# A graph-attention kernel: value operand partly made on GpSimd, a third mask place, and a tail shared by GpSimd and VectorE

## The diff under test

GpSimd makes the products and float16 high parts of groups 3 to 8 of the value operand; `rest` and `lower` stay where they were. From chunk 76 on m1 and m2 have three places each, the third in the first half of `h_own`, no longer read by then. The tail unpacks per batch (mostly two steps in one, 4 instructions of 512 words instead of 8 of 256) into four places, three of them m1, m2 and cmp, free after the last chunk. Of the sums after the last chunk, number 7 and the final ones of groups 2 to 7 go to VectorE, final ones 0 and 1 stay on GpSimd. Outputs have a place each instead of two in turn.

```diff
+EARLY_VALUES = 3
+UM_SLOTS = 4
+THIRD = NCH2 + CPB_B + 4
+POOL_FINALS = 2
...
+def mask_slot(c):
+    return c % 2 if c < THIRD else (c - THIRD + 2) % 3
...
+        third = h_own[:, 0:T // 2, :].rearrange("p t f -> p (t f)").bitcast(U8)
+        masks1 = [m1[:, 0, :], m1[:, 1, :], third[:, 0:CH]]
+        masks2 = [m2[:, 0, :], m2[:, 1, :], third[:, CH:2 * CH]]
...
@@ ScalarE, first block
-                if 2 <= c < CPB - CPX and c % CPX == 1:
-                    high(c // CPX + 2)
@@ VectorE, mask1
-                if c >= 2:
+                if c > THIRD:
+                    dve.wait_ge(S["mm_done"], c - 2)
+                elif c == THIRD:
+                    dve.wait_ge(S["post_done"], OB)
+                elif c >= 2:
                     dve.wait_ge(S["mm_done"], c - 1)
@@ VectorE, rest
-                    dve.wait_ge(S["hi_done"], 2 * n + s + 1)
+                    if n < EARLY_VALUES:
+                        dve.wait_ge(S["hi_done"], 2 * n + s + 1)
+                    else:
+                        dve.wait_ge(S["p_hi_done"], 2 * (n - EARLY_VALUES) + s + 1)
@@ VectorE, unpack
-                if d >= 2:
-                    dve.wait_ge(S["step_done"], d - 1)
+                if k >= UM_SLOTS:
+                    dve.wait_ge(S["step_done"], steps_to(k - UM_SLOTS))
+                elif k > 0:
+                    dve.wait_ge(S["mm_done"], NCH1)
+                    dve.wait_ge(S["pack_done"], len(PACKS))
@@ VectorE, chunks
-                if c == 2:
-                    value(3)
...
-                if c < CPB - 2 * CPX and c % CPX == 1:
-                    value(c // CPX + 3)
@@ VectorE, tail
-            for d in range(len(STEPS)):
-                unpack(d)
-                if d == F_STEP + 2:
+            for k in range(len(BATCHES)):
+                unpack(k)
+                if k == closes[0] + 2:
...
+                    combine(dve, GROUPS - 1, "v_comb_chain")
+                for r in range(POOL_FINALS, GROUPS):
+                    if k == closes[r] + UM_SLOTS:
+                        combine(dve, GROUPS + r, "v_comb_chain")
...
-            combine(dve, UNITS - 1)
@@ GpSimd, after h_mean
+            for n in range(EARLY_VALUES, len(VALUE_TILES)):
+                t0, te = VALUE_TILES[n]
+                ts = slice(t0, te)
+                pool.wait_ge(S["q_done"], 4)
+                pool.wait_ge(S["lo_done"], 2 * (n - 1))
+                for s, (qs, q0) in enumerate(((q1, q), (q1p, qp))):
+                    v = sums[:, n % 2, 0:te - t0, s, :]
+                    pool.tensor_tensor(v[:, :, 0:FO], h_own[:, ts, :], spread(qs[:, ts], te - t0), ALU.mult)\
+                        .then_inc(S["p_v_done"], 1)
+                    pool.tensor_copy(v[:, :, FO], qs[:, ts]).then_inc(S["p_v_done"], 1)
+                    pool.tensor_tensor(v[:, :, FO + 1], qs[:, ts], q0[:, ts], ALU.mult).then_inc(S["p_v_done"], 1)
+                for s in range(2):
+                    pool.wait_ge(S["p_v_done"], 6 * (n - EARLY_VALUES) + 3 * (s + 1))
+                    pool.tensor_copy(w1[:, t0:te, s, 0:W], sums[:, n % 2, 0:te - t0, s, :]).then_inc(S["p_hi_done"], 1)
```

More of the change, by code:

```diff
@@ L273, in build_program @@
                  pk[:, :, :, :].rearrange("p s b x -> p (s b x)").bitcast(F32)]
-        o_sb = edge[:, :, :].rearrange("p s c -> p (s c)").bitcast(F32)[:, 0:2 * UT * FO].rearrange(
-            "p (s t f) -> p s t f", s=2, f=FO)
+        o_sb = edge[:, :, :].rearrange("p s c -> p (s c)").bitcast(F32).rearrange("p (s t f) -> p s t f", s=GROUPS, f=FO)
+        third = h_own[:, 0:T // 2, :].rearrange("p t f -> p (t f)").bitcast(U8)
+        masks1 = [m1[:, 0, :], m1[:, 1, :], third[:, 0:CH]]
+        masks2 = [m2[:, 0, :], m2[:, 1, :], third[:, CH:2 * CH]]
+        unpacked = [um[:, :, :, :].rearrange("p s m x -> p (s m x)").rearrange("p (m x) -> p m x", m=4)]
+        unpacked += [v[:, :, :].rearrange("p s c -> p (s c)").rearrange("p (m x) -> p m x", m=4) for v in (m1, m2, cmp)]
         names = """const_done tr_done ht_done vdots_done f_sb a_in temp_in stats_done aggr_done ve_done seed_done rstd_chain nb_done relu_done own_done sum_done
-            dots_done f_first f1_ps f1_sb f1_out a_row_in gm_chain gm_ps sig_e coef_chain z_done exp_done q_done q2_done v_done hi_done res_done
+            dots_done f_first f1_ps f1_sb f1_out a_row_in gm_chain gm_ps sig_e coef_chain z_done exp_done q_done q2_done v_done hi_done p_v_done p_hi_done res_done
             lo_done h_red h_sum edge_done cmp_done act_cmp_done mask_done pack_chain pack_done mm_done half_done  sums_out
             post_chain post_done w2_done f_sum f_mean_done unpack_done step_done
-            taken_done added_done comb_chain comb_done end_chain end_done""".split()
+            taken_done added_done comb_chain v_comb_chain comb_done v_comb_done final_done v_final_done""".split()
         S = {n: sem(n) for n in names}
@@ L329, in unit_sums, with combined, combine @@
             return sums[:, n % 2, IT_B:IT, :, 0:FO], low[:, IT_B:IT, :, 0:FO]
-        def combine(eng, n):
+        def combined(n):
+            if n < GROUPS - 1:
+                return S["comb_done"], n + 1
+            if n == GROUPS - 1:
+                return S["v_comb_done"], 1
+            r = n - GROUPS
+            return (S["final_done"], r + 1) if r < POOL_FINALS else (S["v_final_done"], r - POOL_FINALS + 1)
+        steps_of = {"comb_chain": 0, "v_comb_chain": 0}
+        def combine(eng, n, chain):
             part, r = divmod(n, GROUPS)
@@ L338, in combine @@
             so, lo = unit_sums(n)
[L339 to L344, removed]
-            def then(op):
[L347 to L354, removed]
+            ts = slice(0, UT) if chain == "comb_chain" else slice(UT, 2 * UT)
+            ta, tb, cu, row = t1[:, ts, :], t2[:, ts, :], d1[:, ts], feat_own[:, r * UT:(r + 1) * UT, :]
+            def then(op):
+                steps_of[chain] += 1
+                op.then_inc(S[chain], 1)
+                eng.wait_ge(S[chain], steps_of[chain])
             if part == 0:
+                eng.wait_ge(S["post_done"], OB + r + 1)
                 then(eng.tensor_scalar(cu, ki[:, sl], nc3, c1, ALU.mult, ALU.add))
@@ L365, in combine @@
             else:
+                eng.wait_ge(*combined(r))
                 eng.wait_ge(S["f_mean_done"], 2)
@@ L376, in combine @@
             then(eng.tensor_tensor(ta, ta, tb, ALU.add))
[L377 to L387, removed]
+            then(eng.tensor_tensor(row if part == 0 else o_sb[:, r, :, :], row, ta, ALU.add))
+            eng.sem_inc(combined(n)[0], 1)
         POST_OPS = 40
@@ L435, in load_pk @@
                 if k >= LOAD_SLOTS:
-                    sp.wait_ge(S["unpack_done"], 4 * steps_to(k - LOAD_SLOTS))
+                    sp.wait_ge(S["unpack_done"], 4 * (k - LOAD_SLOTS + 1))
                 sp.dma_start(pk[:, slot, :, :].rearrange("p b x -> p (b x)"), pk_dram[r, g]).then_inc(pk_in[slot], 16)
@@ L445, in store_out @@
             def store_out(r):
[L446 to L450, removed]
+                sp.wait_ge(*combined(GROUPS + r))
+                sp.dma_start(out[:, r * UT:(r + 1) * UT, :], o_sb[:, r, :, :]).then_inc(o_out[r % 2], 16)
             half_x = XG // 2
@@ L619, in take_unit @@
                 if n >= 2:
-                    act.wait_ge(S["comb_done"], n - 1)
+                    act.wait_ge(*combined(n - 2))
                 for to, part, scale in zip(unit_sums(n), hop2_parts(n), (2.0, 2.0 / LO)):
@@ L779, in mask1 @@
                 dve.wait_ge(S["edge_done"], 2 * (c + 1))
-                if c >= 2:
+                if c > THIRD:
[3 more added lines that the diff above has]
+                elif c >= 2:
                     dve.wait_ge(S["mm_done"], c - 1)
-                dve.scalar_tensor_tensor(m1[:, c % 2, :].bitcast(U32), cmp[:, c % 2, :].bitcast(U32), MASK_BITS,
+                dve.scalar_tensor_tensor(masks1[mask_slot(c)].bitcast(U32), cmp[:, c % 2, :].bitcast(U32), MASK_BITS,
                                          edge[:, c % 2, :].bitcast(U32), ALU.bitwise_and, ALU.bitwise_and)\
@@ L787, in mask2 @@
                 dve.wait_ge(S["mask_done"], 2 * c + 1)
-                dve.scalar_tensor_tensor(m2[:, c % 2, :].bitcast(U32), edge[:, c % 2, :].bitcast(U32), MASK_BITS,
-                                         m1[:, c % 2, :].bitcast(U32), ALU.bitwise_and, ALU.bitwise_xor)\
+                dve.scalar_tensor_tensor(masks2[mask_slot(c)].bitcast(U32), edge[:, c % 2, :].bitcast(U32), MASK_BITS,
+                                         masks1[mask_slot(c)].bitcast(U32), ALU.bitwise_and, ALU.bitwise_xor)\
                     .then_inc(S["mask_done"], 1)
@@ L842, in pack @@
                 dve.wait_ge(S["mask_done"], 2 * c + 2)
-                m1a, m1b, m2a, m2b = (m[:, c % 2, :].bitcast(U32).rearrange("p (b i x) -> p b i x", b=2, i=2)[:, :, i, :]
-                                      for m in (m1, m2) for i in range(2))
```

(61 more changed lines are left out.)

## The program it belongs to

```python
h = relu(layernorm(x))
e = leaky_relu(h @ a[:F] + (h @ a[F:]).T, 0.2)       # 8192 x 8192
U = softmax(where(adj > 0, e, -9e15), axis=1)
prop_u = U @ h
rowsum = sum(U * 0.5 * U, axis=1)
feat = c2 * (prop_u - h*rowsum) + (1 - c2) * (h + prop_u - h*rowsum)
feat = soft_threshold(feat, 1e-6)
pu = U @ feat
out = c1 * (pu + (feat - c3*pu) * rowsum) + (1 - c1) * (c0 * (feat - c3*pu) + (1 - c0) * h0)
return x + out                                        # c = sigmoid(temp)
```

## Where the time went without the edit

| | us |
|---|---|
| time, median of 3 (1055.61 to 1057.69) | 1056.14 |
| the profiled execution's own time | 1056.37 |
| its span (slowest core; 1042.8 to 1054.8 over the cores) | 1054.8 |
| TensorE busy | 827.0 (78%) |
| VectorE busy | 854.2 (81%) |
| ScalarE busy | 757.5 (72%) |
| GpSimd busy | 533.3 (51%) |

### Profiler output for the unedited kernel

One profiled execution on the slowest core, in us unless ns is written; L12 is line 12 of the kernel. 1 busy time (PEld: TensorE's weight loads), 2 busy tenths in 40 slices (PEclk: granted clock), 3 DMA queues, 4 the chain that ended last, 5 costly groups with the idle time before them and its releaser, 6 DMA issues.

```text
span 1054.8 us, 31410 instructions; the slowest of 8 cores (1042.8 to 1054.8 us)
## 1 busy us (share of the span) xinstructions
PE 827.0 (78%) x12525; PEld 809.1 (77%) x12525; DVE 854.2 (81%) x1365; ACT 757.5 (72%) x719; POOL 533.3 (51%) x667
## 2 busy tenths in 40 slices
PE   3965677767767676767699889969889989999775
PEld 2865667667767666767699779969899989999764
DVE  6998999798689678978998999787978868684755
ACT  4877899867867786779687888868877777850001
POOL 2440000880285038403858686764848483664856
PEclk9999899989888987998999998989999999999998
DMA  9997299999999999999999999999999899921121
GB/s 269 318 338 240 77 319 343 323 325 342 344 325 327 341 346 313 345 327 341 293 331 319 323 324 329 302 325 306 339 307 302 311 294 316 304 105 46 38 86 37
DMA packets 49480, 296.45 MB, mean 281 GB/s; under 512 B 5750, under 2 KB 8886, under 8 KB 15670
## 3 DMA queue, kind: packets, MB, share of 16 engines
q1 hardware_dynamic: 49334, 294.45, 84.8%
HBM read 288.36 MB, written 6.06 MB: 279 GB/s over the span
## 4 chain that ended last, share of the span: by engine, by line
DMA 39%; PE 21%; DVE 13%; ACT 11%; issue 9%; POOL 6%; DVEq 0%; ACTq 0%; POOLq 0%; SPq 0%
DMA adjb<-adj 38%; ACT edge L539 8%; PE acc L997 5%; PE acc L995 5%; PE acc L971 5%; PE acc L973 5%; DVE m L788 3%; DVE m L782 3%; DVE cmp L773 2%; ACT cmp L531 1%; PE acc L944 1%; POOL sums L372 1%; DVE um L709 1%; POOL nodes L1066 1%; ACT w L582 1%
## 5 line engine op out<-in xcount | busy, mean ns | idle before, releaser
L995 PE MATMUL acc<-w,m 128*128 128x132 f16 x4096 | 542.7, 230 | 169.6 <-DVE m L788 159.5
L995 PEld LDWEIGHTS acc<-w,m 128*128 128x128 fp8e4 x4096 | 426.7, 104 | 182.2 <-issue 182.2
L997 PE MATMUL acc<-w,m 128*128 128x132 f16 x4096 | 543.0, 233 | 3.2 <-issue 3.2
L539 ACT ACTIVATE edge<-adjb 128x2048 uint8<-128x2048 f32 x248 | 468.7, 1908 | 105.4 <-DMA adjb<-adj 104.1
L997 PEld LDWEIGHTS acc<-w,m 128*128 128x128 fp8e4 x4096 | 417.3, 102 | 3.4 <-issue 3.4
L773 DVE TENSOR_SCALAR cmp<-f1row,nodes 128x512 uint8<-128x512 f32 (+1 forms) x512 | 347.2, 719 | 0.3 <-DVE small L801 0.2
L782 DVE SCALAR_TENSOR_TENSOR m<-cmp,edge 128x1024 uint32<-128x1024 uint32 x128 | 168.2, 1314 | 132.8 <-ACT edge L539 78.4
L531 ACT ACTIVATE cmp<-f1row,nodes 128x512 uint8<-128x512 f32 (+1 forms) x256 | 197.1, 821 | 45.3 <-DVE m L788 45.3
L1100 POOL TENSOR_TENSOR sums<-sums,low 128x528 f32<-128x528 f32 (+1 forms) x12 | 20.7, 1722 | 368.3 <-ACT low L607 368.3
L788 DVE SCALAR_TENSOR_TENSOR m<-edge,m 128x1024 uint32<-128x1024 uint32 x128 | 173.3, 1354 | 0.2
L973 PE MATMUL acc<-w,m 128*128 128x128 f16 x1472 | 169.5, 219 | 0.0
(11 more groups left out here) (156 smaller groups left out, 866.4 us busy)
## 6 DMA issues: line engine op xcount, KB each, us to landing
adjb<-adj SPq DMA_DIRECT2D x248, 1024.0 KB, 16.6
w<-x SPq DMA_DIRECT2D x7, 1024.0 KB, 18.0
mask_scratch<-pk SPq DMA_DIRECT2D x19, 256.0 KB, 18.6
pk<-mask_scratch SPq DMA_DIRECT2D x19, 256.0 KB, 2.7
w<-adj SPq DMA_DIRECT2D x4, 1024.0 KB, 20.1
feat_own<-adj SPq DMA_DIRECT2D x2, 1024.0 KB, 27.3
pk<-adj SPq DMA_DIRECT2D x2, 1024.0 KB, 27.5
f1row<-f_scratch SPq DMA_DIRECT2D x4, 512.0 KB, 11.3
```

The costliest lines, as they stand in the source:

```text
L539: act.activation(edge[:, c % 2, i % 2 * (CH // 2):(i % 2 + 1) * (CH // 2)], half_of(i), ACT.Relu, scale=CLASS_SCALE).then_inc(S["edge_done ...
L995: pe.matmul(acc[:, i, 0:2 * W], m1[:, c % 2, cs].bitcast(F8), w1[:, j, 0, :], start=first, stop=False, skip_group_check=True)
L997: last = pe.matmul(acc[:, i, 2 * W:4 * W], m2[:, c % 2, cs].bitcast(F8), w1[:, j, 1, :], start=False, stop=final, skip_group_check=True)
```

## Timing with the edit

About level: a run takes 0.32% less time than it did.

The changed kernel takes 1053.49 us (median of 20 executions, 1049.15 to 1057.37) against 1056.35 us of the kernel before in the same comparison (1051.31 to 1060.43): ratio 0.9968, 95% interval 0.9954 to 0.9983. It is faster by 0.3%, or some 3 us, where 13 us were forecast. The profiled execution took 1056.99 us; its slowest core has a span of 1055.5 us, the median over the eight cores is 1046.2 us (before: 1054.8 and 1048.5 us). One profile of each kernel resolves long stages to some 2 us only: from chunk 64 to the last first-hop matmul the single cores took 465 to 479 us before and 463 to 474 us after.

The account below looks back on a forecast made before the run. VectorE and ScalarE were taken to pace the kernel first, then the adjacency stream, then TensorE, with VectorE limiting the tail; gains of 3 + 4 + 6, or 13 us off 1056.1, gave 1043 us, range 1033 to 1053 us.

Parts of the forecast that it names:

- 3 us in the first block: First block: six groups leave VectorE and ScalarE; only groups 3 and 4, made before the stream saturates, shorten the path, 3 us.
- 4 us from a third mask place: Late own rows: part of TensorE's 7.6 us idleness from 780 to 920 us can be filled, 4 us.
- 6 us in the tail: Tail: of the 26 us that TensorE idles at the end, about 6 come back.
- some 80 us of work: Tail: VectorE carries some 80 us after the last masks, six final sums included, and becomes the limit.
- the 4 to 5 us forecast: Tail: each of six final sums moved onto VectorE takes 4 to 5 us, estimated from GpSimd's 1281 ns operation.
- 45 were forecast: Tail: the 80 unpacking instructions, mostly of twice the width, take 45 us on VectorE, where all before took some 54.
- loads would no longer wait behind one chain of sums on GpSimd: Tail: loads no longer wait behind one chain of sums on GpSimd; no size of its own was given.
- taking work from an engine shortens it: First block: products (686 ns each) leaving VectorE and copies (632 ns) leaving ScalarE shorten the path, 3 us.
- groups 3 and 4 with 1.5 us each: First block: groups 3 and 4, made before the stream is saturated, shorten the path by some 1.5 us each.
- its strongest rival: First block and tail: GpSimd late or slowing VectorE, loaded VectorE giving back the tail, 1060 us; slower overall had chance 0.08.
- TensorE idles less: From 780 to 920 us: a late mask no longer meets an empty queue, so TensorE's 7.6 us idleness is partly filled.

## Review

### Why the prediction was wrong

The forecast was 1043 us, as a sum of three gains: 3 us in the first block, 4 us from a third mask place, 6 us in the tail. The range of 1033 to 1053 us missed the 1053.49 us; the direction was right. The main cause of the small outcome is that two of the three gains did not come. In the first block GpSimd, now working beside VectorE, lengthened VectorE's compares from 746 to 974 ns, so the engine that was to be relieved was busy for 71.9 us of 75 in place of 69.0. In the tail a line of sums on GpSimd at the end became a line of four sums, 17 us, on VectorE. Below, the mean of the cores is the mean over the chip's eight cores.

**The tail, 6 us forecast: it kept its length.** From the last first-hop matmul to the end it took 97.0 us on the mean of the cores, 97.1 before. The forecast had named VectorE as the limit with some 80 us of work, and still credited 6 us. VectorE was in fact busy for only 59.0 of the last 107 us on the slowest core: not the total of its work but the place of the sums in its order set the end. What the forecast left out is what lies behind the last unpacking. Six final sums go to VectorE, each only after the masks of four later batches are unpacked, so four of them stand in one line at the end. The chain of the slowest core (start us, us, what):

```profile
1035.41 0.61 DVE cmp L886 x3
1036.02 0.35 DVE t L389
...
1040.29 0.44 DVE t L389
...
1044.65 0.44 DVE t L389
...
1049.02 0.44 DVE t L389
```

L389 opens a sum and L398 closes it, so one takes 4.37 us (1040.29 to 1044.65), within the 4 to 5 us forecast; four are 17 us on the chain, with GpSimd idle (0.00 us busy from 1020 us on). The kernel before had such a line too, but on GpSimd: three sums stand in it, the first two whole and the beginning of the third, 6.9 to 7.0 us from one to the next, and behind them the last one on VectorE, from 1048.82 us to 1052.45. On its slowest core:

```profile
1032.24 1.28 POOL sums L372
...
1039.15 1.29 POOL sums L372
...
1046.12 1.28 POOL sums L372
...
1048.82 0.72 DVE sums L372
```

So a line of 20.2 us that began on GpSimd beside the last unpacking (until 1040.78 us) was exchanged for one of 17.0 us that starts only when VectorE has unpacked (1036.02 us).

Unpacking itself did what it should (40.7 us of it where 45 were forecast) and ended 7.4 us earlier than before (5.6 us earlier counted from the last first-hop matmul), but from there to the end it now takes 19.5 us in place of 14.0. With the eight sums dealt in turn to GpSimd and VectorE, and nothing else altered, two sums stand behind the last unpacking, the tail takes 91.4 us, and the kernel's ratio to the one before falls to 0.9922 (0.9897 to 0.9947). This is the shown cause of the missing 6 us: the order and place of the sums, not TensorE, whose last matmul ended 3.4 us sooner than before.

That loads would no longer wait behind one chain of sums on GpSimd did not free them either. The loads of packed masks and the stores of outputs share one queue, and a store still waits for its sum. On the slowest core:

```profile
1016.84 0.44 DVE edge L398
1017.45 0.34 SPq L460
1017.88 4.61 DMA pk<-mask_scratch
1022.64 0.43 DVE cmp L884
```

The sum ends (L398), then the queue issues its store (L460) and the load behind it, then VectorE can unpack: three such turns stand on the chain, with loads of 2.80, 4.61 and 2.84 us. From 950 us to the end VectorE waited for loads for 11.8 to 17.8 us, by core, and in the kernel before for 4.8 to 7.6. With the sums dealt in turn such turns remain, with 10.2 to 12.3 us of waiting; what they cost by themselves was not tried.

**The first block, 3 us forecast: it lost 2 us.** The step that failed is that taking work from an engine shortens it. From 100 to 175 us on core 0 the products left VectorE, 6.8 us for the large ones and 3.4 for the small operations with them. The compares, which stayed, grew by 7.8 us: first the kernel before, then the changed one (busy, mean ns):

```profile
L773 DVE TENSOR_SCALAR cmp<-f1row,nodes 128x1024 uint8<-128x1024 f32 x38 | 27.3, 746 | 0.0
L827 DVE TENSOR_TENSOR sums<-h_own,nodes 128x512 f32<-128x512 f32 x10 | 6.8, 684 | 0.0
```

```profile
L781 DVE TENSOR_SCALAR cmp<-f1row,nodes 128x1024 uint8<-128x1024 f32 x37 | 35.1, 974 | 0.0
L1112 POOL TENSOR_TENSOR sums<-nodes 128x8 f32<-128x8 f32 x10 | 8.4, 838 | 0.0
```

That is 7.8 us more for one compare less, and the masks and residues (with one mask more) took another 3.8, so what stayed grew by more than the 10.2 us that left. GpSimd's operations are long as well: 838 ns for 8 elements per partition, where VectorE took 166 for the same in the kernel before. The trace of the kernel before had already shown the price, at a place that the forecast did not look at:

```profile
L773 DVE TENSOR_SCALAR cmp<-f1row,nodes 128x1024 uint8<-128x1024 f32 x7 | 9.7, 1404 | 0.0
L773 DVE TENSOR_SCALAR cmp<-f1row,nodes 128x1024 uint8<-128x1024 f32 x21 | 15.1, 748 | 0.0
```

The first line is from 210 to 230 us on core 0, where GpSimd makes features and is busy for 18.2 of 20 us, the second from 240 to 280 us, where it is idle. The page "SBUF — State Buffer" of the Trainium skill, section "Who interferes with whom", has these two engines take turns at one pair of ports, each blocking the other for a whole instruction in some of VectorE's modes; the numbers here agree with that in kind. That GpSimd's presence and not the lateness of its results does it was shown by letting it make the same products for nobody beside a VectorE that made its own: the compares went from 749 to 885 ns, chunk 16 came 10.4 us later, and the kernel took 1069.16 us in place of 1064.87. The work repeats every two chunks, and one such turn shows which engines are on the path. Before, ScalarE's and VectorE's parts alternate and the turn is 11.90 us (116.42 to 128.32); after, it is VectorE alone and 12.53 us (118.14 to 130.67):

```profile
116.42 0.64 ACT w L576
117.15 0.49 DVE sums L837
...
122.56 1.16 ACT w L582 x2
123.72 3.50 ACT edge L539 x2
...
128.32 0.64 ACT w L576
```

```profile
118.14 0.70 DVE sums L852
118.84 1.56 DVE m L794
...
121.36 1.21 DVE m L800
...
130.67 0.70 DVE sums L852
```

Lateness is a second part. Group 3 came through GpSimd on the chain, from 90.52 us (L1109) to the end of the cast at 97.28 on core 0, and chunk 4 started 1.7 us late; the forecast had credited groups 3 and 4 with 1.5 us each. On the mean of the cores this was won back by chunk 6 (117.5 us in both kernels). From there each turn of two chunks loses 0.6 us, up to 2.5 us at chunk 14, and 2.0 are left at chunk 16. With the values back on VectorE and ScalarE alone, chunk 16 came at 176.4 us in place of 178.1. In the time this part cost some 1 to 4 us, with intervals that don't say it closer: the ratio went from 0.9968 to 0.9958 where the third mask place was in, and from 1.0005 to 0.9967 where it was not. The forecast had named this as its strongest rival, GpSimd late and slowing VectorE in the first block and VectorE giving back the tail, at 1060 us; its mechanism is what happened, but smaller, since the third mask place gained.

**The third mask place, 4 us forecast: right in its mechanism, and the source of what was gained.** VectorE's wait for TensorE ahead of a mask nearly vanished (24.5 to 36.0 us over the cores before, at most 2.9 after), and TensorE waited less for masks (21.3 us on the mean of the cores before, 15.8 after). Waits from 630 to 930 us on the slowest core, before and after (total us, times, longest):

```profile
DVE m L782 <- PE acc L973: 33.1, 16, 5.6
PE acc L995 <- DVE m L788: 26.5, 9, 6.1
```

```profile
PE acc L1017 <- DVE m L800: 12.2, 3, 5.4
PE acc L1017 <- DVE h_own L800: 2.7, 1, 2.7
```

With two mask places again and the rest of the change kept, the ratio went from 0.9968 to 1.0005; with the third place alone in the kernel before it is 0.9932 (0.9905 to 0.9959), 3.9 us on the mean of the cores. On its own this part looks at least as fast as the whole change, though the intervals overlap slightly. But beside the new tail and with the values on VectorE and ScalarE it brought only some 1 us (0.9967 without it, 0.9958 with it, on two chips), so that the size forecast was met is in part luck. TensorE idles less, as the forecast argued: from 780 to 920 us it is busy 136.8 us on the mean of the cores in place of 134.8, though on the slowest core, which fell behind the others there, 130.36 in place of 132.38. What may stand against a larger gain is the adjacency, which no run here tried: from 630 to 930 us ScalarE waited 41.2 us for it on the mean of the cores, 30.5 before.

**What stays open.** The parts do not seem to add. On the mean of the cores the third place alone brings 3.9 +- 0.8 us and the new tail alone 1.8 +- 0.5, in sum 5.7 +- 0.9, both together 2.9 +- 0.5 (each against the kernel before on the same chip, but the last on another chip than the first two). If this is no chance, which of the two loses in the other's presence was not found; the profile of the two together shows a tail of 96.6 us, as with the new tail alone (96.7).

### What to carry to other kernels

Before moving element-wise work from VectorE to GpSimd, compare how long VectorE's remaining instructions of one form take in stretches with GpSimd busy and with it idle; here the trace of before had both, 1404 and 748 ns for one compare. What stayed on VectorE grew by more than the 10.2 us that left, and the engine that was to be relieved became the only one on the path. Count a tail from its last producer: what matters of a split of work is how many pieces stand in line after the last input is there, and on which engine, not their total. And change one part at a time where parts can oppose each other: one of these three, alone, measured no less than the whole.

### What the runs showed of the hardware that was not expected

- VectorE and GpSimd slow each other even where neither waits for the other: compares of 128x1024 took 746 to 749 ns with GpSimd idle, 885 with GpSimd on private places, 974 with GpSimd on the values; a GpSimd product of 128x8 took 751 to 1097 ns beside them, and one on VectorE 166. Beside GpSimd's making of features the same compares took 1404 ns. The page "Perfetto Trace Analysis" of the Trainium skill, section "Optimizing Scalar/DVE Operations", warns that moving work between these two might not help; here it made things slower.
- The price of one unpacking instruction depends more on GpSimd than on its size. Sorted by what GpSimd did meanwhile, over all cores: 256 words took 287 ns with GpSimd idle and 735 where it was busy for over 80% of the instruction (kernel before); 512 words took 422 and 771 (changed kernel). The means of 424 and 545 are mixtures of such cases.
- In every kernel the slowest core lies 4 to 6 us above the mean of the cores on average, more than any effect of this change; the same core is not slow each time (per-core means over 20 executions of the changed kernel lie within 1046.2 to 1047.8 us).
